# One tile of each block fetched row by row from two DMA queues, and ring slots at one width

## What was changed

In every block from block 3 on, GpSimd leaves out tile 27. Its 128 rows are fetched by 128 DMAs of one row (1 KB) each: SyncE issues 68 of them, two blocks ahead, and ScalarE 60, spread over 40 tile steps. Each issuing engine reads the numbers of the rows from a small table into registers, eight at a time; SyncE loads that table, one row of numbers for each block. The rows land in four buffers that lie over the raw weights, which are no longer needed then. For that, the ring's slots from block 2 on become 192 columns wide and all lie in `spread`, where six of the 17 lay over `below` and `w_raw` before. SyncE also reads the four starts of a block's edges in one go instead of one by one.

```diff
@@ -68,12 +68,17 @@
     OPEN = 2
     RING = 11
     WIDE_FROM, WIDE = 2, 17
+    FETCHED, FETCH_FROM = 27, 3
+    BY_SYNC = 68
+    BEFORE, DURING = 54, 40
+    BUFFERS, NUMBERS, NUMBERS_AHEAD = 4, 4, 3
...
     SPAN = 8
+    NARROW = max(SPAN, 2 * SHARED) * R
...
@@ -123,13 +128,13 @@
     ends = list(range(len(flat)))
     ends_before = [sum(1 for end in ends if end < n) for n in range(len(flat))]
 
-    slot_of, last_user, user = [], [], {}
+    slot, last_user = [], []
     for n in range(len(flat)):
         later = n - start_of[WIDE_FROM]
-        slot_of.append(n % RING if later < 0 else
-                       (start_of[WIDE_FROM] + later % WIDE) % RING if later % WIDE < RING else later % WIDE)
-        last_user.append(user.get(slot_of[n], -1))
-        user[slot_of[n]] = n
+        slot.append((n % RING * WMAX, WMAX) if later < 0 else (later % WIDE * NARROW, NARROW))
+        at, size = slot[n]
+        last_user.append(max([m for m in range(max(0, n - 2 * WIDE), n)
+                              if slot[m][0] < at + size and at < slot[m][0] + slot[m][1]], default=-1))
...
@@ -225,7 +230,8 @@
 
         pad_i = sb("pad_i", [64, 2, PART_EDGES // 64], I32)
 
-        raw = sb("raw", [BT, 4, P], I32)
+        raw_all = sb("raw", [P, 4, P], I32)
+        raw = raw_all[0:BT, :, :]
...
@@ -293,10 +299,10 @@
         hit_dst = spare[:, 0:2 * SROW].bitcast(I32).rearrange("p (q e) -> p q e", q=2)
         bound_row, first_tile, first_near = (spare[:, n:n + BOUNDS]
                                              for n in range(2 * SROW, 2 * SROW + 3 * BOUNDS, BOUNDS))
-        over_below = below.rearrange("p c b -> p (c b)")
-        over_w_raw = w_raw.rearrange("p a k n -> p (a k n)")
-        fit = SC * BOUNDS // WMAX
-        assert WIDE - RING <= fit + 2 * KH * F // WMAX
+        over_spread = spread.rearrange("p n w -> p (n w)")
+        fetched_rows = w_raw.rearrange("p a k n -> p (a k) n")
+        row_numbers = raw_all[64:65, :, :]
+        assert WIDE * NARROW <= RING * WMAX and 2 * KH == BUFFERS and BT <= 64
 
         col_iota = spread[:, RING - 1, :]
         over_a = a_hi[0:1, 1, 0, :, :].bitcast(F32).rearrange("p r n -> p (r n)")
@@ -305,12 +311,7 @@
 
         def spread_at(n):
 
-            later = slot_of[n] - RING
-            if later < 0:
-                return spread[:, slot_of[n], :]
-            if later < fit:
-                return over_below[:, later * WMAX:later * WMAX + WMAX]
-            return over_w_raw[:, (later - fit) * WMAX:(later - fit) * WMAX + WMAX]
+            return over_spread[:, slot[n][0]:slot[n][0] + slot[n][1]]
 
         hit_cmp = z_rows.rearrange("p n f -> p (n f)")[:, 0:2 * SROW].rearrange("p (q e) -> p q e", q=2)
 
...
@@ -445,10 +449,44 @@
 
...
+        fetches = [b for b in range(NB) if b >= FETCH_FROM]
+
+        def is_fetched(b, row):
+
+            return row == FETCHED and b in fetches
+
+        def fetched_at(b):
+
+            return fetched_rows[:, fetches.index(b) % BUFFERS, :]
+
+        def row_read(b):
+
+            return signals(row_done[b, FETCHED])
+
+        def buffer_emptied(eng, b):
+
+            before = fetches.index(b) - BUFFERS
+            if before >= 0:
+                eng.wait_ge(tiles_summed, row_read(fetches[before]))
+
...
+        def fetch(eng, kind, b, begin, stop, arrived):
+
+            for e in range(begin, stop):
+                if (e - begin) % 8 == 0:
+                    _, numbers = nc.values_load_multi_w_load_instructions(
+                        row_numbers[0:1, b % NUMBERS, e:min(e + 8, stop)], engines=[kind], min_val=0, max_val=N - 1,
+                        skip_runtime_bounds_check_because="a source is the number of a row of x")
+                eng.dma_start(fetched_at(b)[e:e + 1, :], x[bass.ds(numbers[(e - begin) % 8], 1), :]).then_inc(
+                    arrived[b % 4], 16)
+
...
@@ -468,12 +506,41 @@
         def fast_sync(sp):
             def load_edges(b):
 
+                n = GROUPS * (b - 1)
+                _, first = nc.values_load_multi_w_load_instructions(
+                    first_i[0:1, n:n + GROUPS], engines=[mybir.EngineType.SP], min_val=0, max_val=E,
+                    skip_runtime_bounds_check_because="VectorE makes them multiples of 128 up to E")
                 for s in range(GROUPS):
-                    n = GROUPS * (b - 1) + s
-                    first = sp.value_load(first_i[0:1, n:n + 1], min_val=0, max_val=E)
                     sp.dma_start(raw[PT * s:PT * s + PT, :, :],
-                                 packed[:, bass.ds(first, PART_EDGES)].rearrange("a (j p) -> j a p", p=P)).then_inc(
+                                 packed[:, bass.ds(first[s], PART_EDGES)].rearrange("a (j p) -> j a p", p=P)).then_inc(
                                      edges_in, 16)
+
+            def load_numbers(b):
+
+                n = GROUPS * (b - 1) + FETCHED // PT
+                if b - NUMBERS in fetches:
+                    sp.wait_ge(tiles_summed, row_read(b - NUMBERS))
+                first = sp.value_load(first_i[0:1, n:n + 1], min_val=0, max_val=E)
+                sp.dma_start(row_numbers[0:1, b % NUMBERS, :],
+                             packed[0:1, bass.ds(first + FETCHED % PT * P, P)]).then_inc(numbers_in[b % 4], 16)
+
+            def fetch_rows(b, begin, stop):
+
+                if begin == 0:
+                    sp.wait_ge(numbers_in[b % 4], 16 * times(b))
+                    buffer_emptied(sp, b)
+                fetch(sp, mybir.EngineType.SP, b, begin, stop, by_sync_in)
+
+            def fetch_now(b, half):
+
+                if BY_SYNC == P:
+                    for early in (0, 1):
+                        f = b + 3 - early
+                        if f in fetches:
+                            at = P // 4 * (2 * early + half)
+                            fetch_rows(f, at, at + P // 4)
+                elif b + 2 in fetches:
+                    fetch_rows(b + 2, *((0, 40) if half == 0 else (40, BY_SYNC)))
 
...
@@ -508,15 +575,23 @@
...
+            for b in range(1, NUMBERS_AHEAD + 1):
+                if b in fetches:
+                    load_numbers(b)
+            sp.wait_ge(w_lower_made, R)
             for b in range(1, NB):
                 if b + 3 < NB:
                     raw_left(b + 3)
                     load_edges(b + 3)
+                if b + NUMBERS_AHEAD in fetches:
+                    load_numbers(b + NUMBERS_AHEAD)
+                fetch_now(b, 0)
 
                 sp.wait_ge(rows_normalised, b)
                 rows_of = min(SB, N - b * SB)
                 sp.dma_start(out[(b - 1) * SB:b * SB, :], z_out[:, :]).then_inc(rows_out, 16)
                 sp.dma_start(xr[0:rows_of, :], x[b * SB:b * SB + rows_of, :]).then_inc(own_rows_in, 16)
+                fetch_now(b, 1)
...
@@ -579,6 +654,8 @@
             def gather_block(b):
                 pool.wait_ge(keys_made, b + 1)
                 for row in own_tiles(b):
+                    if is_fetched(b, row):
+                        continue
...
@@ -901,6 +978,31 @@
                                    ps_a[:, g % OPEN, h, 0:nodes * R].rearrange("p (n r) -> p r n", r=R),
                                    ACT.Copy).then_inc(a_upper_made, 1)
 
+            def fetch_rows(n):
+
+                for b in fetches:
+                    at = row_done[b, FETCHED] - BEFORE
+                    if at <= n < at + DURING:
+                        def upto_step(t):
+                            return BY_SYNC + (P - BY_SYNC) * t // DURING
+                        begin, stop = upto_step(n - at), upto_step(n - at + 1)
+                        if n == at:
+                            act.wait_ge(w_lower_made, R)
+                            act.wait_ge(numbers_in[b % 4], 16 * times(b))
+                            buffer_emptied(act, b)
+                        for e in range(begin, stop):
+                            if (e - BY_SYNC) % 8 == 0:
+                                _, numbers = nc.values_load_multi_w_load_instructions(
+                                    row_numbers[0:1, b % NUMBERS, e:min(e + 8, P)],
+                                    engines=[mybir.EngineType.Activation], min_val=0, max_val=N - 1,
+                                    skip_runtime_bounds_check_because="a source is the number of a row of x")
+                                waiting[b] = numbers
+                            act.dma_start(fetched_at(b)[e:e + 1, :],
+                                          x[bass.ds(waiting[b][(e - BY_SYNC) % 8], 1), :]).then_inc(
+                                              by_scalar_in[b % 4], 16)
+
+            waiting = {}
+
...
@@ -923,6 +1025,8 @@
                         wait(act, variance_steps, b, 2, -2)
                         act.activation(z_std[:, :], z_mv[:, 1:2], ACT.Sqrt, bias=eps_col[:, :]).then_inc(
                             deviation_made, 1)
+                    if sums:
+                        fetch_rows(start_of[b] + t)
 
             convert_edges(0)
```

(20 more changed lines are left out.)

## The computation

```python
transformed = jnp.einsum('ni,rio->rno', h, weight)      # 16 relations, 256 x 256 each
msg = transformed[rel_type, src] * norm
out = jax.ops.segment_sum(msg, dst, num_segments=h.shape[0])
...
x = _layernorm(x + out, axis=-1)
```

## Where the time went without the edit

| | |
|---|---|
| time, median of 3 runs | 2054.65 us (2054.6 to 2055.1) |
| the profiled execution's own time | 2056.02 us |
| its span | 2054.3 us |
| TensorE matmul, weight load busy | 1726.7 us (84%), 1543.2 us (75%) |
| GpSimd busy | 1535.8 us (75%) |
| VectorE, ScalarE busy | 1156.0 us (56%), 275.5 us (13%) |
| software_dynamic queue q0 | 77,760 packets, 212.43 MB, 35.4% of 16 DMA engines |
| hardware_dynamic queue q1 | 29,342 packets, 21.02 MB, 3.5% |

### One profiled run, no edit

One profiled execution on the slowest core, in us unless ns is written; L12 is line 12 of the kernel. 1 busy time (PEld: TensorE's weight loads), 2 busy tenths in 40 slices (PEclk: granted clock), 3 DMA queues, 4 the chain that ended last, 5 costly groups with the idle time before them and its releaser, 6 DMA issues. The chain is left out here.

```text
span 2054.3 us, 37355 instructions
## 1 busy us (share of the span) xinstructions
PE 1726.7 (84%) x11984; PEld 1543.2 (75%) x11984; DVE 1156.0 (56%) x3456; ACT 275.5 (13%) x605; POOL 1535.8 (75%) x1647
## 2 busy tenths in 40 slices
PE   5898888888888888888888888888888888788888
PEld 4797777777777777777777777777777777777777
DVE  5766555555555556555555555555655555555543
ACT  1221111111111111111111111111111111111110
POOL 7777777777777777777777777777777777777774
PEclk8999999999999999999999999999999999999999
DMA  6544334333433333334333433333333433333332
GB/s 202 151 118 115 115 113 118 113 115 113 118 113 114 113 118 113 114 113 118 113 114 113 118 113 115 112 117 113 113 114 113 118 114 114 113 118 113 113 111 72
DMA packets 107729, 239.23 MB, mean 116 GB/s; under 512 B 31226, under 2 KB 55642, under 8 KB 107482
## 3 DMA queue, kind: packets, MB, share of 16 engines
q0 software_dynamic: 77760, 212.43, 35.4%
q1 hardware_dynamic: 29342, 21.02, 3.5%
q10 hardware_dynamic: 440, 3.32, 0.4%
HBM read 230.23 MB, written 9.72 MB: 117 GB/s over the span
## 5 line engine op out<-in xcount | busy, mean ns | idle before, releaser
L549 POOL DMA_INDIRECT rows<-in_x,idx x1614 | 1527.9, 947 | 491.7 <-issue 310.7
L1054 PE MATMUL ps_a<-spread,rows 128*128 128x128 f32 (+2 forms) x5700 | 898.4, 292 | 221.3 <-DMA rows<-in_x,idx 114.2
L1054 PEld LDWEIGHTS ps_a<-spread,rows 128*128 128x128 f32 x5700 | 775.7, 200 | 332.7 <-issue 270.8
L999 PE MATMUL ps_z<-w_parts,a_hi 128*128 128x512 f32 x1568 | 757.2, 484 | 1.1 <-DVE a_lo L779 1.1
L779 DVE TENSOR_TENSOR a_lo<-ps_a,a_hi 128x512 fp32r<-128x512 f32 x392 | 251.6, 684 | 766.3 <-ACT a_hi L900 766.2
L1001 PE MATMUL ps_z<-w_parts,a_lo 128*128 128x256 f32 x1568 | 444.1, 283 | 0.0
L822 DVE TENSOR_SCALAR spread<-ps_i,meta 128x128 f32<-128x128 f32 (+1 forms) x1255 | 432.6, 408 | 8.4 <-PE ps_a L1054 2.1
L900 ACT ACTIVATE a_hi<-ps_a 128x512 fp32r<-128x512 f32 x392 | 212.5, 594 | 1514.0 <-PE ps_a L1054 1514.0
L999 PEld LDWEIGHTS ps_z<-w_parts,a_hi 128*128 128x128 f32 x1568 | 309.3, 197 | 4.0 <-DVE a_lo L779 1.4
L1001 PEld LDWEIGHTS ps_z<-w_parts,a_lo 128*128 128x128 f32 x1568 | 308.6, 197 | 0.0
L1054 PE MATMUL ps_a<-w_raw,rows 128*128 128x128 f32 (+1 forms) x1452 | 224.6, 286 | 48.7 <-DMA rows<-in_x,idx 37.1
(11 more groups left out here) (102 smaller groups left out, 339.5 us busy)
## 6 DMA issues: line engine op xcount, KB each, us to landing
rows<-in_x,idx POOLq DMA_INDIRECT x1614, 2.8
xr<-in_x SPq DMA_DIRECT2D x48, 128.0 KB
out<-z_rows SPq DMA_DIRECT2D x48, 128.0 KB
w_raw<-in_L_gnn_weight SPq DMA_DIRECT2D x16, 256.0 KB, 2.9
raw<-packed SPq DMA_DIRECT2D x192, 20.0 KB
packed<-in_src ACTq DMA_DIRECT2D x1, 805.7 KB
packed<-in_dst ACTq DMA_DIRECT2D x1, 805.7 KB
packed<-in_edge_type ACTq DMA_DIRECT2D x1, 805.7 KB
```

What stands on the lines that cost most here:

```text
L549: pool.indirect_dma_start(rows[:, row, :], None, x, bass.IndirectOffsetOnAxis(ap=index, axis=0)).then_inc(arrived, 16)
L999: pe.matmul(zk, a_hi[:, ak, h, r, :], w_parts[:, r, h, :, :].rearrange("p a f -> p (a f)"), start=n == 0, stop=False, skip_group_check=True)
L1054: ins = pe.matmul(ps_a[:, g % OPEN, h, columns_of], rows[:, step.row, h * P:(h + 1) * P], spread_at(n)[:, (begin - step.first) * R:(stop - ...
```

## A guess before measuring

The prediction took GpSimd's gathers as the bound: 2054.65 us less 57.5 us for 46 gathers left out is 1997, plus 3 us for the fetches' start and later-landing rows, giving 2000 us, range 1993 to 2080.

## Timing with the edit

New time over old: 0.9762, so faster.

| | before | after |
|---|---|---|
| time, median | 2054.88 us (2054.6 to 2055.14, 4 runs) | 2005.82 us (2002.53 to 2009.3, 4 runs) |
| span of the profiled execution | 2054.3 us | 2004.3 us |
| mean granted clock of TensorE | 0.958 | 0.935 |

The ratio is 0.9762, with a 95% interval of 0.9745 to 0.9778: 49 us faster, within the range and 6 us above the predicted 2000 us.

The account below looks back on a forecast made before the run.

Parts of the forecast that it names:

- GpSimd bounds the kernel: GpSimd's gathers: 947 ns each plus 0.30 us idle, a pitch of 1.25 us; 33 of them make a block of 41.3 us.
- the forecast for the gathers: GpSimd, blocks 3 to 48: one gather fewer in each, 46 x 1.25 = 57.5 us saved.
- TensorE has 3.7 us of waiting for rows in a block: TensorE waits 3.7 us per block for gathered rows, more than the 1.25 us taken, so it should follow.
- The ring's new width is neutral: The ring of slots: it keeps its 17 slots, so its change of width should cost or gain nothing.
- GpSimd stays the bound: Each block: 32 gathers, about 40 us; SyncE's 68 issues at 0.4 to 0.5 us plus some 5 us must fit.
- Some 3 us for the start and for rows that land later: Added to 1997 us: 3 us for the fetches' start and rows landing later beside some 5,900 more DMAs.
- The way to a slower kernel: SyncE's issues at 0.645 us: 48.9 us a block, TensorE waits for fetched rows, about 2404 us; any slowdown over 0.2%: 0.26.

## Afterwards

### Why the prediction was right in its direction and 6 us short in its size

The kernel went from 2054.88 to 2005.82 us because GpSimd, whose indirect gathers set the pace, makes 46 fewer of them; that alone is worth 57.9 us. It would have reached about 1998 us, as with 64 rows issued by each engine, if SyncE had not needed 40.8 us a block for its part and so held TensorE back.

- *GpSimd bounds the kernel, one gather every 1.25 us, 33 a block; its 75% of busy time hides that it is never free.* Right. With the one gather left out of each block and nothing put in its place (TensorE then multiplies what stands in the buffers) the kernel took 1997.1 us, 57.9 us less than the 2055.01 us of the kernel before beside it; the forecast for the gathers was 57.5 us. With the fetches kept and the gather put back it took 2055.98 us, the time of before.
- *TensorE has 3.7 us of waiting for rows in a block, so it follows a cut of 1.25 us.* Right: the kernel without fetches shows that it keeps up at 40 us a block. TensorE's busy 84% was no obstacle.
- *The ring's new width is neutral.* Right: with the ring and the edge loads changed alone the kernel took 2054.4 us beside 2055.01 us.
- *GpSimd stays the bound, since what is added fits in 40 us: SyncE's 68 issues at an estimated 0.4 to 0.5 us, and some 5 us of its other work.* This step failed, by a little. An issue took 0.50 us, the upper end, so 34.1 us in all, and the other work took 6.7 us, not 5: the row of numbers and the register load ahead of each half, 3.1 us together, stood in no term. That makes 40.8 us for SyncE against 40.0 us for GpSimd, where the upper end of the forecast was 39.0. SyncE's edge loads were early by 22.0 us at first and had no lead left by about 700 us (TensorE's waits for `spread` were 2.5 us from 600 to 700 us and 9.0 us from 900 to 1000 us). From then on SyncE set TensorE's pace. GpSimd kept its own: its last gather started at 1975.24 us, and at 1974.51 us with four of SyncE's issues given to ScalarE. So TensorE fell 21.9 us behind its time in that kernel, and made up most of it in the last blocks. With those four issues moved the kernel took 1998.45 us, so the overrun cost some 7 us; with eight more given to SyncE than in the change it took 2193.93 us, in a single run.
- *Some 3 us for the start and for rows that land later.* Not needed: with 64 rows issued by each engine the kernel is 1.4 us above the one with no fetches, which is within the intervals. That the time came out only 6 us above the forecast is in part luck: these 3 us, put in for another reason, stand against 8.7 us (2005.82 less 1997.1).
- *The way to a slower kernel: issues so slow that SyncE needs 48.9 us a block, and TensorE waits for the fetched rows.* The overrun is what happened, at 40.8 us. But what came late was not the fetched rows, which left SyncE 16.7 us before TensorE read them. It was the loads of the edges' numbers, which follow the fetches in SyncE's program. TensorE's wait for them shows under the name of `spread`, two engines further on: from 1200 to 1650 us 73.2 us of waits for VectorE's `spread`, the longest 7.4 us, beside 67.1 us of ScalarE's waits for `raw<-packed`.

The traces bear out that the loss lies in the issuing and not in the transfers: with the same 5,888 DMAs, only issued in equal halves, it is gone, and a gather takes 948 ns with the fetches and 947 ns without. Nor was TensorE at its limit: with nothing to wait for it did one of the last blocks in 31.4 us. The Trainium skill, "DMA: Bandwidth & Descriptors", section "Issuing engines are not separate DMA queues", says that DMAs issued on several engines run on the same 16 DMA engines and interleave, and that spreading them over issuers saves only the sequencers' time to initiate. By that rule equal halves can save issue time alone, here four issues or 2.0 us a block of SyncE's 40.8, and the trace agrees: SyncE waits again, and the time fell from 2005.82 to 1998.45 us. The same sentence calls that issue time usually small beside the DMA itself; for rows of 1 KB it was not. An issue took 0.50 us, 34.1 of SyncE's 40.8 us a block, while the time that a DMA's packets took was some 0.07 us of one DMA engine, an estimate from the rise of SyncE's queue from 3.5% to 4.3% of 16 engines over the 3174 DMAs added to it (3128 rows and 46 rows of numbers).

### What to carry to other kernels

An engine whose busy share is 75% can be the bound: take the pitch of its instructions, busy time and the idle time before each, and see whether pitch times count gives the period. When work is moved to an engine that only issues, budget that engine's whole program per period, register loads and small fixed loads too, against the new period of the old bound and not the old one: here 2% over budget took back 7 us of 57, and 12% over (44.7 us against 40.0) made the kernel 6.6% slower. When such an engine overruns, look for the wait further downstream, here two engines on, and compare an early stretch with a late one, since its lead hides the overrun at first. The old bound can go on at its own pace meanwhile, filling its buffers ahead, so look at which engine ends late and not only at which one is busiest.

### What the runs showed of the hardware

- An issue from a register's address: SyncE's busy time for one is 0.23 us and its pitch 0.41 us, and every eighth waits for a load of eight registers, 0.78 to 0.81 us in these rows. From the chain of the kernel after, in order of time, without its pieces of up to 0.05 us (L480 is the load, L483 an issue):

```profile
1009.63 0.81 SPq L480
1010.61 0.26 SPq L483
1011.05 0.23 SPq L483
1011.46 0.23 SPq L483
1011.87 0.22 SPq L483
1012.28 0.23 SPq L483
1012.68 0.23 SPq L483
1013.09 0.23 SPq L483
1013.50 0.23 SPq L483
1013.76 0.78 SPq L480
```

  A load and eight issues are 1013.76 - 1009.63 = 4.13 us, 0.52 us for each issue with its share of the load. The 0.50 us above leave out the first load of each half.
- A DMA of one row added just two packets: ScalarE's queue q10 went from 440 to 5960 packets for 2760 more DMAs, SyncE's q1 from 29,342 to 35,690 for 3174. The 5,888 rows and 46 rows of numbers raised the DMA engines' share little: q1 and q10 together went from 3.9% to 5.3%.
- TensorE's granted clock followed its pauses. The kernel after, 200 to 600 us and 1200 to 1600 us (busy us of each engine, then the granted clock, DMA share and GB/s):

```profile
200.00:600.00 400.00, 347.86 (x2456) 314.69 (x2454) 233.21 (x684) 55.12 (x120) 302.67 (x320) 0.96 0.42 118
1200.00:1600.00 400.00, 332.72 (x2379) 310.10 (x2380) 225.91 (x664) 53.70 (x117) 302.01 (x320) 0.91 0.42 118
```

  In the second stretch, with pauses of up to 7.4 us, about one a block, the mean is 0.91 of the full 2.4 GHz. In the last blocks, with no pause from 1914.2 to 1945.6 us, it is 1.00. With 76 rows issued by SyncE, and pauses of up to 12.2 us, the run's mean was 0.876, and with 64 rows by each engine, where the longest was 3.4 us, 0.955. TensorE waits where the clock is lower, so the clock is taken as a consequence here; it was not tried by itself.
